# Where the compact M products, the filler matmuls and two low parts stand at the end of the prologue of an audio tower

## The diff under test

The compact M products move behind G3, and the copy of their result on ScalarE behind the first cast. The eight fills ahead of the wide M and most of those behind G3 go. The low parts of tiles 2 and 5 of the first unit are made by GpSimd, like the other four. In the first slot VectorE takes the row maximum ahead of its last cast, no longer behind it.

```diff
-        LOWS_BY_PE = (2, 5)
+        POOL_ALONE = 2
         def is_on_pool(p, k):
-            return k % TILES in ON_POOL and not (p == 0 and k in LOWS_BY_PE)
+            return k % TILES in ON_POOL or (p, k) == (0, POOL_ALONE)
...
@@ TensorE, slot
-                        if S == 0:
-                            difference(1)
...
-                    def difference(n):
-                        k = LOWS_BY_PE[n]
-                        pe.wait_ge(mixed_ready, k + 1)
-                        if n:
-                            pe.wait_ge(lo_ready[False], n)
-                        dst = ps[:, LOW_BANK, 0:PW]
-                        pe.matmul(dst, ident[:], fx[:, k % 4], start=True, stop=False)
-                        pe.wait_ge(hi_ready, k + 1)
-                        pe.matmul(dst, minus[:], Fh[:, 0, k // FT, k % FT, :], start=False, stop=True
-                                  ).then_inc(difference_ready, 1)
@@ TensorE, prologue
-                        pe.wait_ge(b_step, SIGNS_BEGUN + 4 * (D - 1))
-                        keep_busy(4, FILL_BANK)
-                        pe.wait_ge(b_step, SIGNED)
-                        keep_busy(4, FILL_BANK)
                         pe.wait_ge(rest_free, RESTS_TAKEN[R_WALL + 2])
                         m_products(M_BANK, 2 * H, ident[0:BH, 0:2 * H], wide_ready)
                         keep_busy(2, FILL_BANK)
                         product(T_G1)
+                        product(T_G2)
+                        product(T_G3)
                         pe.wait_ge(rest_free, RESTS_TAKEN[-1])
                         m_products(COMPACT_BANK, B, bmask[0:BH, 0:B], m_ready)
-                        product(T_G2)
-                        product(T_G3)
-                        pe.wait_ge(side_free, PROLOGUE.index(T_G2) + 1)
-                        keep_busy(5, FILL_BANK)
-                        for n in range(FT):
-                            pe.wait_ge(mixed_ready, n + 1)
-                            keep_busy(2, FILL_BANK)
-                        difference(0)
+                        pe.wait_ge(mixed_ready, 1)
+                        keep_busy(1, FILL_BANK)
+                        pe.wait_ge(mixed_ready, 2)
+                        keep_busy(1, FILL_BANK)
@@ ScalarE, prologue
-                        act.wait_ge(m_ready, 1)
-                        nc.scalar.copy(mch[:]...).then_inc(mch_ready, 1)
                         act.wait_ge(piece_ready, PIECES_OF[T_G3])
                         scaled(0, 4, 0)
                         for n in range(TILES):
                             high(n)
+                            if n == 0:
+                                act.wait_ge(m_ready, 1)
+                                nc.scalar.copy(mch[:]...).then_inc(mch_ready, 1)
                             if n >= 3:
                                 scaled(0, n + 2, 0)
@@ VectorE, low
-                        if exists and n in LOWS_BY_PE:
-                            dve.wait_ge(difference_ready, LOWS_BY_PE.index(n) + 1)
-                            nv.tensor_copy(Fl[:, u % 2, o, ft, :], ps[:, LOW_BANK, 0:PW]).then_inc(lo_ready[False], 1)
-                        elif exists and not is_on_pool(p, k):
+                        if exists and not is_on_pool(p, k):
@@ VectorE, slot
                         if len(two) == 2:
-                            step(p, tile_at(s, two[1]), par)
+                            if S:
+                                step(p, tile_at(s, two[1]), par)
+                            else:
+                                mixed(p, tile_at(s, two[1]), par)
+                                row_max(S)
+                                high(p, tile_at(s, two[1]) - 1, par)
...
-                        row_max(S)
+                        if S:
+                            row_max(S)
@@ VectorE, prologue
-                        low(0, 2, 0)
```

More of the change, by code:

```diff
@@ L787, in audio_tower @@
         ON_POOL = (0, 1, 3, 4, 5)
-        LOWS_BY_PE = (2, 5)
+        POOL_ALONE = 2
         def is_on_pool(p, k):
-            return k % TILES in ON_POOL and not (p == 0 and k in LOWS_BY_PE)
+            return k % TILES in ON_POOL or (p, k) == (0, POOL_ALONE)
         def lows(p, k, on_pool):
             share = len(ON_POOL) if on_pool else TILES - len(ON_POOL)
-            moved = int((p, k) >= (0, LOWS_BY_PE[-1])) * (-1 if on_pool else 1)
+            moved = int((p, k) >= (0, POOL_ALONE)) * (1 if on_pool else -1)
             return moved + share * (UNITS * p + k // TILES) + sum((j in ON_POOL) == on_pool for j in range(k % TILES + 1))
@@ L820, in audio_tower @@
                 sem("mcl_ready"))
-            difference_ready, twin_ready = sem("difference_ready"), sem("twin_ready")
+            twin_ready = sem("twin_ready")
             qs_high, piece_ready = sem("qs_high"), sem("piece_ready")
@@ L826, in audio_tower @@
             REST_BANKS = (2, 1, 6)
-            LOW_BANK, FILL_BANK = 1, 0
+            FILL_BANK = 0
             WALL_THIRDS = ((0, 348), (348, 696), (696, 2 * (E + E * C)))
@@ L1501, in prologue @@
                         scaled(0, 3, 0)
-                        act.wait_ge(m_ready, 1)
-                        nc.scalar.copy(mch[:].rearrange("p b j -> p j b"),
-                                       ps[:, COMPACT_BANK, 0:12 * B].rearrange("p (j b) -> p j b", b=B)).then_inc(mch_ready, 1)
                         act.wait_ge(piece_ready, PIECES_OF[T_G3])
@@ L1508, in prologue @@
                             high(n)
+                            if n == 0:
+                                act.wait_ge(m_ready, 1)
+                                nc.scalar.copy(mch[:].rearrange("p b j -> p j b"),
+                                               ps[:, COMPACT_BANK, 0:12 * B].rearrange("p (j b) -> p j b", b=B)
+                                               ).then_inc(mch_ready, 1)
                             if n >= 3:
```

## The program it belongs to

```python
h = tok(x)                         # convolution of signs (3 taps), batch norm -> (64, 248, 64)
h = h + attn(layernorm(h))
h = h + ffn(layernorm(h))          # gelu, 8 experts, the best one of each token, times its probability

def attn(x):                       # 8 heads of 8 channels
    q, k, v = split(x @ w_qkv.T + b_qkv)
    qgr, kgr = qr(q).Q, qr(k).Q
    grass = (qgr @ kgr.T) ** 2 * grassman_scale
    dots = q @ k.T
    a = batch_norm(concat([dots * scale, dots ** 2 * riem_scale, grass]))   # 24 channels
    a = softmax(conv_w . a + conv_b)                                        # mixed to 8 heads
    return (a @ v) @ w_proj.T + b_proj
```

## Baseline

| | us |
|---|---|
| median of 3 runs | 311.62 (311.42 to 312.48) |
| the profiled execution, its time | 312.43 |
| its span on the slowest core (5) | 310.6 |
| TensorE busy | 291.5 (94%) |
| VectorE busy | 258.4 (83%) |
| ScalarE busy | 220.4 (71%) |
| GpSimd busy | 185.8 (60%) |

### Its profile

How to read it: one execution, slowest core, us unless ns; L and a number is a source line. 1 busy time by engine, 2 the same in 40 slices (tenths; PEclk the granted TensorE clock), 3 DMA queues, 4 the chain that set the end, 5 groups by cost and what they waited for, 6 DMA issues and landing times.

```text
span 310.6 us, 6886 instructions; the slowest of 8 cores (306.2 to 310.6 us)
## 1 busy us (share of the span) xinstructions
PE 291.5 (94%) x2543; PEld 260.5 (84%) x2543; DVE 258.4 (83%) x595; ACT 220.4 (71%) x447; POOL 185.8 (60%) x231
## 2 busy tenths in 40 slices
PE   7889999998999999999998999999999999899990
PEld 3678568797998988999997889899899988699990
DVE  3657864799899999999899999989999863578875
ACT  2557575768797887888778778787787877937440
POOL 7481000677567777856577766667575544257895
PEclk9999597897999999999999999999999999999997
DMA  7732000000000000000000000000000000000002
GB/s 172 245 79 58 1 0 2 0 3 0 2 0 2 2 2 2 0 2 0 2 0 3 2 1 2 1 2 0 3 2 0 3 0 2 0 3 0 2 9 56
DMA packets 6517, 5.19 MB, mean 17 GB/s; under 512 B 4589, under 2 KB 5973, under 8 KB 6485
## 3 DMA queue, kind: packets, MB, share of 16 engines
q1 hardware_dynamic: 5753, 4.19, 5.5%
q10 hardware_dynamic: 732, 0.58, 0.7%
HBM read 3.24 MB, written 0.51 MB: 12 GB/s over the span
## 4 chain that ended last, share of the span: by engine, by line
PE 61%; DVE 18%; issue 8%; POOL 5%; ACT 3%; DMA 3%; ACTq 0%; DVEq 0%; SPq 0%; POOLq 0%
PE ps L1066 26%; PE ps L988 7%; PE ps L1081 6%; DVE fx L1789 6%; DVE Fh L1798 4%; PE ps L1096 4%; PE ps L1163 3%; POOL Fl L1592 3%; DVE nmax L1888 2%; DMA kconv<-in_kconv 2%; PE ps L1019 2%; PE ps L1013 1%; PE ps L985 1%; PE ps L1044 1%; PE ps L1202 1%
## 5 line engine op out<-in xcount | busy, mean ns | idle before, releaser
L1592 POOL TENSOR_TENSOR Fl<-fx,Fh 128x496 fp32r<-128x496 f32 x79 | 100.6, 1278 | 72.8 <-DVE Fh L1798 61.4
L1066 PE MATMUL ps<-fkh,Fh 128*124 128x248 f32 x384 | 71.5, 295 | 0.3 <-DVE Fh L1798 0.3
L1789 DVE SCALAR_TENSOR_TENSOR fx<-fg,mix,ps 128x496 f32<-128x496 f32 x96 | 68.8, 721 | 1.1 <-ACT ps L1308 0.9
L1066 PE MATMUL ps<-fkh,Fl 128*124 128x248 f32 x384 | 65.8, 280 | 2.2 <-POOL Fl L1592 2.2
L1308 ACT ACTIVATE ps<-fq,mix 128x496 f32<-128x496 f32 x96 | 65.6, 685 | 1.2 <-DVE fx L1789 1.1
L1066 PE MATMUL ps<-fkl,Fh 128*124 128x248 f32 x384 | 65.0, 278 | 0.0
L1372 ACT ACTIVATE prob<-ps,nmax 124x248 f32<-124x248 f32 x128 | 52.9, 467 | 13.0 <-DVE nmax L1888 12.8
L1066 PEld LDWEIGHTS ps<-fkh,Fh 128*124 128x124 f32 x384 | 54.2, 187 | 2.6 <-DVE Fh L1798 1.0
L1066 PEld LDWEIGHTS ps<-fkh,Fl 128*124 128x124 f32 x384 | 53.3, 186 | 3.4 <-POOL Fl L1592 3.4
L1798 DVE CAST Fh<-fx 128x496 fp32r<-128x496 f32 x90 | 54.7, 608 | 0.0
L1381 ACT COPY probT<-ps 124x496 f32<-124x496 f32 x62 | 35.6, 574 | 25.2 <-PE ps L1081 24.7
(11 more groups left out here) (271 smaller groups left out, 514.2 us busy)
## 6 DMA issues: line engine op xcount, KB each, us to landing
xt<-in_x SPq DMA_DIRECT2D x3, 224.0 KB, 5.7
late<-in_late SPq DMA_DIRECT2D x1, 644.0 KB, 10.2
oT<-in_wall SPq DMA_DIRECT2D x1, 520.0 KB, 10.7
zs<-zh SPq DMA_DIRECT2D x8, 62.0 KB, 2.1
zs<-zl SPq DMA_DIRECT2D x8, 62.0 KB, 2.2
out_dram<-h_all SPq DMA_DIRECT2D x4, 112.0 KB
wf<-in_wf SPq DMA_DIRECT2D x1, 416.0 KB, 9.1
weights<-in_weights SPq DMA_DIRECT2D x1, 256.0 KB, 7.1
```

The lines of the kernel that those rows point to most:

```text
L1066: mm = pe.matmul(dst, F_[:, u % 2, o, ft, b * N + t * NT:b * N + (t + 1) * NT], k_[:, par, ft, b * N:(b + 1) * N], start=n == 0, stop=n == ...
L1592: gp.tensor_tensor(Fl[:, u % 2, o, ft, :], fx[:, k % 4], Fh[:, u % 2, o, ft, :].bitcast(F32), ALU.subtract).then_inc(lo_ready[True], 1)
L1789: nv.scalar_tensor_tensor(out=fx[:, k % 4], in0=fg[:, (par + shift) % 2, ft, :], scalar=mix[:, 1, ft, head:head + 1], in1=part(n), op0=ALU ...
```

## On the chip

New time over old: 0.9905, so faster.

The changed kernel takes 309.42 us (median; the ratio to the kernel before is 0.9905, 95% interval 0.9879 to 0.9931), against 312.12 us before in the same comparison: about 3.0 us less (0.0095 x 312.12), so faster by more than 0.3%.

The account below looks back on a forecast made before the run. The prediction took the prologue as one chain without overlap at its end, and TensorE as the steady state's bound. 311.62 us less 4.0 for earlier mixes plus 0.8 for low clock gave about 308.4 us, range 306.8 to 310.7.

Parts of the forecast that it names:

- The first term: Prologue chain up to the mixes: they begin some 4.0 us earlier, taken off the 311.62 us.
- The second: First slots: 0.8 us added to the time for a low granted clock while TensorE has gaps.
- The fills ahead of the wide M are worth about 1.0 us: Prologue, ahead of the wide M: eight fills take 1.80 us; about 1.0 us is not won because ScalarE still scales.
- The compact M is worth its 2.22 us, and the mixes begin 4.0 us earlier: Prologue, between G1 and G2: the products stand there 2.22 us; with them behind G3, mixes begin some 4.0 us earlier.
- Six low parts on GpSimd eat little of it: Behind the first mix: six low parts on GpSimd at 1.23 us each take little of the 4 us.
- The first slots come 3.6 to 4.5 us earlier: Start of the slots: sixth low part ends about 59.8, first row maximum about 60.5 instead of 65.14; 3.6 to 4.5 us earlier.
- A low clock in the first slots gives back 0.5 to 1 us: First slots: TensorE has gaps between 52 and 60 us with only two fills; low clock costs about 0.5 to 1 us.
- The shift stays to the end: Steady state, where TensorE is the bound: starting it earlier should shift everything to the end of the kernel.
- The way to the other side: First three slots: half clock without fills costs some 1.6 us each, 5 us in all, giving 312.6 us; slower 0.05.

## Review

### Why the prediction was right, and where a step of it was wrong

The forecast was 308.4 us (306.8 to 310.7), from a first mix about 4.0 us earlier, less about 0.8 us lost to a low clock. Measured: 309.42 us, ratio 0.9905 (0.9879 to 0.9931), about 3.0 us less where 3.2 were forecast. The first term was right in its mechanism. The second was too small (1.25 us by the marks below, against 0.8) and its reason was wrong, so part of the closeness is luck.

**The main cause.** The 48 compact M products no longer stand between G1 and G2. With them alone put back into the changed kernel no gain in time is left: ratio to the kernel before 1.0002 (0.9974 to 1.0031), and the first mix comes 2.26 us later after the end of `spread` (8.44 instead of 6.18 us), the last row maximum 2.11 us later, of 2.77 won. The second part is the eight fills ahead of the wide M: with them alone put back the ratio is 0.9959 (0.9929 to 0.9988) and the mix 1.42 us later. Together that is 3.7 of the 3.9 us by which the mix came earlier (10.07 to 6.18). These medians can differ by 0.3 us between executions. Most of the gain lies on the late cores, which set the time: after the end of `spread` the second row maximum now starts at 21.57 instead of 24.87 us on the latest core, and at 20.82 instead of 21.56 on the earliest; the earliest before was the only core that had kept the full clock.

- *The fills ahead of the wide M are worth about 1.0 us, as ScalarE's three scales hide the rest of 1.80:* right in kind, a little small; 1.42 at the mix, 1.24 at the second row maximum.
- *The compact M is worth its 2.22 us, and the mixes begin 4.0 us earlier:* right, 2.26 and 3.9. The two terms that were worked out (1.0 and 2.22) add up to 3.2; the 0.8 us up to 4.0 had no sum behind them.
- *Six low parts on GpSimd eat little of it:* right, about 0.5 us (below). With tiles 2 and 5 given back to TensorE, the way from the mix to the second row maximum takes 14.91 us instead of 15.01, so that way is no cheaper beside the rest of the change.
- *The first slots come 3.6 to 4.5 us earlier:* this step failed. The first row maximum came 3.55 us earlier (19.83 to 16.28), the second only 2.64 (23.83 to 21.19). The forecast's own figures for the first row maximum (60.5 instead of 65.14) even make 4.6. This row maximum was a poor mark, as the change itself pulls it ahead of a cast that still has to be done.
- *A low clock in the first slots gives back 0.5 to 1 us:* too small, and the reason failed. From the mix to the second row maximum the changed kernel takes 15.01 us and the one before 13.76, so 1.25 us are given back. With the row maximum alone put back behind the cast it takes 14.29 us at the same half clock: the order accounts for 0.7 us. The forecast put no price on the reordering. VectorE runs in order, so it idles 1.55 us for the scores while a ready cast stands behind the wait. The remaining 0.5 us lies ahead of the first low terms, which start 5.32 us behind the mix instead of 4.83. Before, GpSimd made two of the three low parts that they need and TensorE waited for VectorE's copy of the third; now it waits for GpSimd's third, which ends at 55.55 us on core 2, with the low terms at 55.63. GpSimd's low parts stand there without a gap, 1.26 us each, so neither TensorE's clock nor ScalarE's copy of the compact M among the casts held this start. With tiles 2 and 5 given back to TensorE the low terms start 5.93 us behind the mix, so that way is no faster in the changed kernel.
- *The shift stays to the end:* right, 2.64 us at the second row maximum and 2.77 at the last.
- *The way to the other side, three slots at half clock costing 5 us:* the price of 1.6 us a slot came from no row. The half clock did last over the first slot (0.50 until 62 us on core 2, 1.00 from 64 us on), but it fell together with the wait for GpSimd's low parts. With eleven fills behind G3 instead of two the clock came back earlier (0.99 from 56 to 58 us on one core, against 0.50), the fills cost as much as that brought, and the ratio was 0.9895 (0.9863 to 0.9928), the same.

What the forecast did not see is that the parts need each other. The compact M moved alone in the old kernel made it slower, ratio 1.0061 (1.0035 to 1.0087): on cores at half clock the 48 products (2.73 us), eleven fills (4.91 us) and a difference stand in a row on TensorE ahead of the first scores. Put back one at a time into the changed kernel, neither the late fills nor the differences cost anything that shows between the mix and the second row maximum, where TensorE waits for GpSimd's low parts anyway; all in place together, with the eight early fills, they cost more than the move won. Which of them the move needs gone was not tried pair by pair.

### What to carry to other kernels

Work that a later stage needs, and that stands on the chain only by its place in an engine's queue, can be moved behind the last thing that the chain needs from that engine; look first at what it then stands in front of, since the move here lost 0.6% while the fillers and two low parts of the old kernel were left around it, and carried a gain of 1% once they were moved or gone. Undo the parts of a bundled change one by one and also try its main part alone: the first tells what each is worth now, the second whether it rests on the others. Mark progress by an instruction that the change does not reorder.

### What the runs showed of the hardware that had not been expected

- The granted clock of cores that run the same program in the same execution differed in the same stretch. With the compact M moved alone, core 4 showed 1.00 from 50 to 52 us, where core 0 showed 0.50 with TensorE busy for the whole 2.00 us; the 48 products took 1.57 us on the one and 2.73 on the other. The kernel before parts in the same way: core 3 at 1.00 took 1.57 us for these products and 306.2 us in all, core 0 at 0.50 took 2.73 and 308.6. Why one core falls and another does not stays open. A chain with TensorE in it is therefore to be costed at both levels, and on eight cores the slower one sets the time.
- VectorE's cast of `fx` to `Fh` took 0.41 us at 61.06 and 1.05 us at 62.03 on core 2 of the changed kernel. In the second case GpSimd was in a subtract from 61.55 to 62.81 (1.26 us), and the cast ended 0.27 us behind it (62.03 + 1.05 = 63.08). The Trainium skill, page "SBUF — State Buffer", section "SBUF: two separate sides", says that a VectorE operation in a 2-port performance mode shares one pair of ports with GpSimd, and that whichever of the two starts first holds the pair for its whole instruction while the other waits. The trace agrees, with the cast ending just behind the subtract; which mode the cast ran in no view here names. So a cast put beside GpSimd's work costs more than its row alone says.
